# A graph network's edges put in order by source: 391 indirect scatters beside the first experts in place of one-hot products beside the second attention layer

**Profile.** The page is one execution under the profiler, slowest core; times in us unless marked ns, Lnnn a source line. Parts: engine busy times, 40 slices in busy tenths (PEclk is TensorE's granted clock), DMA queues, the critical chain, the costliest instruction groups (busy, mean ns, idle before and its releaser), DMA issues. The chain is left out here.

```text
span 3806.8 us, 48544 instructions
## 1 busy us (share of the span) xinstructions
PE 2709.3 (71%) x12817; PEld 2127.0 (56%) x12818; DVE 2261.8 (59%) x5723; ACT 1247.6 (33%) x3892; POOL 1993.1 (52%) x1742
## 2 busy tenths in 40 slices
PE   2477476776578889988639999997066655655993
PEld 1465354655345556666437889996044433455991
DVE  4488988777658999998852022222555544552337
ACT  0244233443346667776523223332000000112330
POOL 0688865886178878888400011112477777303317
PEclk9567666677789999999759999998588888757995
DMA  3433233332233333333040201111443333314224
GB/s 78 96 83 86 55 70 60 83 86 63 69 90 88 83 78 78 80 83 83 17 145 1 89 26 38 37 37 44 146 145 102 103 103 103 54 34 132 73 63 137
DMA packets 409127, 296.91 MB, mean 78 GB/s; under 512 B 278730, under 2 KB 355425, under 8 KB 408833
## 3 DMA queue, kind: packets, MB, share of 16 engines
q0 software_dynamic: 70576, 196.04, 19.6%
q1 hardware_dynamic: 337828, 97.38, 10.5%
q10 hardware_dynamic: 460, 0.40, 0.0%
HBM read 251.53 MB, written 42.55 MB: 77 GB/s over the span
## 5 line engine op out<-in xcount | busy, mean ns | idle before, releaser
L609 POOL DMA_INDIRECT arena<-table,arena x830 | 901.2, 1086 | 319.8 <-issue 192.1
L796 PE MATMUL bank<-arena 128*128 128x264 f32 x1660 | 597.6, 519 | 141.4 <-POOL arena L620 73.5
L1433 POOL DMA_INDIRECT arena<-token_rows,arena x120 | 137.6, 1146 | 955.7 <-PE bank L1664 463.7
L796 PEld LDWEIGHTS bank<-arena 128*128 128x128 f32 x1660 | 392.5, 251 | 275.5 <-POOL arena L620 92.8
L1926 POOL DMA_INDIRECT arena<-norm_table,arena x415 | 406.2, 979 | 171.1 <-issue 162.5
L620 POOL TENSOR_TENSOR arena<-arena 128x1024 f32<-128x1024 f32 x208 | 400.3, 1926 | 153.5 <-PE bank L796 63.1
L897 DVE TENSOR_TENSOR arena<-arena,bank 128x264 f32 x830 | 355.1, 428 | 121.8 <-DVE arena L897 86.4
L1985 PE MATMUL bank<-arena 128*128 128x258 f32 x830 | 283.4, 500 | 169.9 <-DMA arena<-norm_table,arena 168.2
L1577 PE MATMUL bank<-arena 128*128 128x128 f32 x2816 | 337.9, 276 | 0.2 <-DVE arena L1866 0.2
L2052 DVE TENSOR_TENSOR arena<-arena,bank 128x258 f32 x415 | 176.0, 424 | 271.7 <-PE bank L1985 244.5
L1985 PEld LDWEIGHTS bank<-arena 128*128 128x128 f32 x830 | 193.3, 244 | 250.4 <-DMA arena<-norm_table,arena 214.0
(11 more groups left out here) (293 smaller groups left out, 4231.2 us busy)
## 6 DMA issues: line engine op xcount, KB each, us to landing
arena<-in_L_ffn_w SPq DMA_DIRECT2D x32, 512.0 KB, 7.5
expert_rows<-arena SPq DMA_DIRECT2D x120, 128.0 KB
arena<-table,arena POOLq DMA_INDIRECT x830, 2.9
arena<-in_L_ffn_W1p SPq DMA_DIRECT2D x8, 1024.0 KB, 15.8
arena<-in_L_ffn_W2p SPq DMA_DIRECT2D x8, 1024.0 KB, 11.9
arena<-norm_table,arena POOLq DMA_INDIRECT x415, 2.8
table<-arena SPq DMA_DIRECT2D x48, 132.0 KB, 1.7
token_rows<-arena SPq DMA_DIRECT2D x48, 128.0 KB, 1.7
```

What stands on the lines that cost most here:

```text
L609: g_.indirect_dma_start(out=ring[:, s0 + k, :], out_offset=None, in_=tables[layer], in_offset=bass.IndirectOffsetOnAxis(ap=item_src[:, c:c ...
L796: p.matmul(bank[sum_banks[i % 4]][:, 0:ROW], sum_hot[:, half + k, :], messages[:, half + k, :], start=True, stop=True).then_inc(sums_psum, 1)
```

**Timings so far.**

- time, median of 3: 3791.8 us (3788.29 to 3802.68)
- the profiled execution's own time, its span: 3808.16 us, 3806.8 us
- busy TensorE, VectorE, ScalarE, GpSimd: 71%, 59%, 33%, 52%
- granted TensorE clock, mean: 0.815
- second layer's gathers: 1057.66 to 1819.77 us
- second layer's last multiply on GpSimd ends: 1886.22 us
- first expert tile gathered: from 2227.69 us

**Task.**

```python
def reference(x, src, dst, ...):
    edge_index = jnp.stack([src, dst])
    x = x + _L0_gnn_ref(_layernorm(x), src, dst, ...)   # two attention layers, 8 heads
    x = x + _L0_ffn_ref(_layernorm(x)[None], ...)[0]    # shared expert + top 2 of 8 experts
    x = x + _L1_gnn_ref(_layernorm(x), ..., edge_index) # mean over neighbours
    x = x + _L1_ffn_ref(_layernorm(x)[None], ...)[0]    # top 2 of 16 experts
    return x

def _L1_gnn_ref(x, W1, b1, W2, b2, edge_index):
    dst = edge_index[0]          # the edges' src
    nbr = edge_index[1]          # the edges' dst
    agg = segment_sum(x[nbr], dst, num_segments=n)
    cnt = segment_sum(ones, dst, num_segments=n)
    mean = agg / maximum(cnt, 1.0)[:, None]
    return x @ W1.T + b1 + mean @ W2.T + b2
```

**Patch.** The one-hot inversion goes away. VectorE turns each edge's tile and row into one address, row x 415 + tile. A DRAM buffer of 128 x 415 words is filled with zeros early in the first attention layer. GpSimd then writes the edges' values to their addresses with 391 indirect DMAs, each of 128 words of 4 bytes: 241 of them when it has finished the second attention layer and before it gathers the first expert tile, the other 150 three at a time after the gather of each expert tile from the fifth on. At the start of the neighbour mean SyncE waits until all have landed and loads the list back into SBUF.

```diff
-    edge_to_tile = sbuf("edge_to_tile", [P, N_COL])
-    edge_to_row = sbuf("edge_to_row", [P, N_COL])
+    edge_at = sbuf("edge_place", [P, N_COL], U32)
...
+    sorted_places = dram("sorted_places", (P * NI, 1))
...
         for s in range(NG + LAG + 1):
-            if layer == 1 and s == 0:
-                invert_gpsimd(g_)
...
-            if layer == 1:
-                invert_scalar(a, s)
...
-            else:
-                invert_tensor(p, s)
...
-            else:
-                invert_vector(v, s)
...
+    placed, placed_from = gathered, list(counts)
     FULL = (N_COL - 1) * P
+    PLACE_PER = 3
+    PLACE_FIRST = N_COL - PLACE_PER * (NTILES[0] - 6)

     def sort_sync_begin(q):
         q.wait_ge(sort_ready, SORT_PADDED)
+        q.dma_start(sorted_places.rearrange("(p c) w -> p (c w)", p=P), sorted_value).then_inc(sorted_row_landed, 16)
...
-            split(v, sort_pos, sort_src, edge_to_tile, edge_to_row)
-            vo.wait()
+            split(v, sort_pos, sort_src, sort_to_tile, sort_to_row)
+            vo.wait()
+            vo(v.scalar_tensor_tensor(edge_at, sort_to_row, float(NI), sort_to_tile, ALU.mult, ALU.add))
...
-    def invert_tensor(p, s):
-        for c in columns(s):
-            p.wait_ge(to_row_ready, c + 1)
-            p.wait_ge(to_tile_ready, c + 1)
-            p.matmul(bank[INV][:, 0:NI], to_row[:, c % 8, :], to_tile[:, c % 8, :], start=(c == 0),
-                     stop=(c == N_COL - 1)).then_inc(placed_psum, 1)
+    def place_edges(g, columns):
+
+        for c in columns:
+            n = P if c < N_COL - 1 else E - FULL
+            g.indirect_dma_start(
+                out=sorted_places, out_offset=bass.IndirectOffsetOnAxis(ap=edge_at[0:n, c:c + 1], axis=0),
+                in_=edge_value[0:n, c:c + 1], in_offset=None,
+            ).then_inc(placed[c % 16], 16)
+
+    def sorted_back_sync(q):
+        for i in range(16):
+            q.wait_ge(placed[i], placed_from[i] + 16 * ceil_div(N_COL - i, 16))
+        q.dma_start(sorted_value, sorted_places.rearrange("(p c) w -> p (c w)", p=P)).then_inc(sorted_row_landed, 16)
...
     def experts_gpsimd(g, layer):
         m = spaces[layer]
+        if layer == 0:
+            g.wait_ge(sort_ready, SORT_PLACES)
+            g.wait_ge(sorted_row_landed, 48)
+            place_edges(g, range(0, PLACE_FIRST))
...
+            if layer == 0 and q >= 4:
+                place_edges(g, range(PLACE_FIRST + (q - 4) * PLACE_PER, min(N_COL, PLACE_FIRST + (q - 3) * PLACE_PER)))
...
     def mean_sync(q):
+        sorted_back_sync(q)
         q.wait_ge(pair_added, 2 * NT)
...
+        v.wait_ge(sorted_row_landed, 64)
         vo(v.tensor_scalar(s_loc, sorted_value, -1.0, None, ALU.add))
```

More of the change, by code:

```diff
@@ L432, in build @@
     sort_pos = arena.take(N_COL)
-    sort_void = arena.take(N_COL)
     sort_cmp = arena.take(NIC, NT)
@@ L438, in build @@
     SQ = len(by_source.chunks)
[L440 to L444, removed]
+    sort_to_tile, sort_to_row = sort_tile, sort_dst.bitcast(F32)
+    arena.used = max(arena.used, ring_end[1])
     weights_landed = sem("gat_weights_landed")
@@ L1108, in build @@
     sort_ready = sem("sort_vector")
-    SORT_PADDED, SORT_MEMBERS, SORT_TILES, SORT_PLACES = 2, 2 + SQ, 3 + SQ, 4 + SQ
+    SORT_PADDED, SORT_MEMBERS, SORT_TILES, SORT_PLACES = 3, 3 + SQ, 4 + SQ, 5 + SQ
     sort_in_landed = sem("sort_edges_landed")
     sorted_row_landed = sem("sorted_tile_row_landed")
-    to_row_ready = sem("to_row_ready")
-    to_tile_ready = sem("to_tile_ready")
-    placed_psum = sem("edges_placed")
+    placed, placed_from = gathered, list(counts)
     FULL = (N_COL - 1) * P
+    PLACE_PER = 3
+    PLACE_FIRST = N_COL - PLACE_PER * (NTILES[0] - 6)
     def sort_sync_begin(q):
         q.wait_ge(sort_ready, SORT_PADDED)
+        q.dma_start(sorted_places.rearrange("(p c) w -> p (c w)", p=P), sorted_value).then_inc(sorted_row_landed, 16)
         for whole, to in ((dr["src"], sort_src), (dr["dst"], sort_dst)):
@@ L1127, in sort_sync_end @@
             q.dma_start(sorted_tile.rearrange("(c p) -> p c", p=P), sort_tiles_i).then_inc(sorted_row_landed, 16)
-        q.wait_ge(sorted_row_landed, 16)
+        q.wait_ge(sorted_row_landed, 32)
         q.dma_start(sorted_tile_row, sorted_tile[0:NI].unsqueeze(0)).then_inc(sorted_row_landed, 16)
@@ L1140, in sort_vector @@
         if z == 0:
+            v.memset(sorted_value, 0.0).then_inc(sort_ready, 1)
             v.memset(sort_src[:, N_COL - 1:N_COL], 1 << 20).then_inc(sort_ready, 1)
@@ L1154, in sort_vector @@
             vo(v.tensor_copy(sort_tile, sort_src))
-            vo.wait()
-            vo(v.tensor_scalar(sort_void, sort_tile, float(NT), None, ALU.is_ge))
         if 1 <= z <= SQ:
@@ L1169, in sort_vector @@
             vo.wait()
-            vo(v.tensor_tensor(sort_pos, sort_pos, sort_void, ALU.subtract))
+            split(v, sort_pos, sort_src, sort_to_tile, sort_to_row)
             vo.wait()
-            split(v, sort_pos, sort_src, edge_to_tile, edge_to_row)
-            vo.wait()
+            vo(v.scalar_tensor_tensor(edge_at, sort_to_row, float(NI), sort_to_tile, ALU.mult, ALU.add))
             bucket_tiles(v, by_source, NI, sort_cmp, sort_tiles_f, sort_tiles_i).then_inc(sort_ready, 1)
             v.memset(x[:, NT - 1, :], 0.0).then_inc(sort_ready, 1)
-    def columns(s):
-        return range((s - 1) * INV_PER, min(N_COL, s * INV_PER)) if s else ()
@@ L1304, in build @@
     spaces = [expert_space(0, 0, None), expert_space(1, after_w1, w1_next)]
+    for c_ in range(N_COL):
+        counts[c_ % 16] += 16
     x_ready = sem("x_after_attention")
@@ L2021, in mean_vector @@
         sums_flat = sums.rearrange("p a b -> p (a b)")
-        v.wait_ge(sorted_row_landed, 32)
         vo.wait()
```

**Estimate beforehand.** GpSimd was taken to bound the second attention layer: 38 us from its pace plus 7 us from early gathers, less 3 us for small delays, about 42 us saved, giving 3750 us, range 3715 to 3795.

**Effect.** The kernel now needs 1.3% less time.

The kernel after the change takes 3751.0 us (median of 4, 3745.95 to 3759.2) beside 3797.2 us for the kernel before on the same chip (median of 4): a ratio of 0.9873, 95% interval 0.9828 to 0.9918. The profiled executions have spans of 3747.6 and 3806.8 us.

The account below looks back on a forecast made before the run.

Parts of the forecast that it names:

- GpSimd sets the pace, and only its slowdown comes back: Second attention layer: GpSimd leads at 7.57 us a group against 7.14 in the first layer; 88 groups return 38 us.
- The gathers ahead of the first multiply: Second attention layer, before GpSimd's first multiply: an estimated further 7 us saved.
- Neither is the bound: Second attention layer: the removed 235.4 us of VectorE and 307.5 us of TensorE do not come back as such.
- The lower TensorE clock costs nothing: Second attention layer: a granted clock of 0.73 instead of 0.94 costs nothing as long as GpSimd leads.
- The scatters fit: GpSimd's 341.5 us idle before the expert tiles holds 241 scatters (301 us); 150 more, three a tile, leave TensorE undisturbed.
- 40 us of slack: GpSimd's idle time before the first expert tile: room left after the first 241 scatters, priced as gathers.
- The way to the other side: Single-word scatters cost 2 us: 241 take 482 us, first expert tile 141 us later, about 3890 us; slower, chance 0.12.
- small delays: Allowance of 3 us taken off the gain, stated after the list's load back, which hides behind half the tiles.

**Why the prediction was right, and where its reasons were not.**

The main cause of the gain: VectorE's 391 comparisons are gone from the second attention layer. Put back alone, with a result that nobody reads, they raise the time from 3751.0 to 3787.4 us and the layer (from its first gather to the end of its last multiply on GpSimd) from 777.9 to 821.9 us, 44.0 of the 50.7 us by which the change shortened it. ScalarE's matrices and TensorE's products put back without them cost nothing: 3745.5 us. Within the layer the comparisons alone bring back 27.7 of the 40.4 us saved between the first multiply and the last gather, and make the tail behind the last gather 10.9 us longer, where the change had saved 3.0. With all three parts back the stretch in between is 36.0 us longer, so beside the comparisons the other two seem to have a share of some 8 us (one trace each). A group is four gathers and one multiply of GpSimd.

1. **GpSimd sets the pace, and only its slowdown comes back: right.** The prediction took 7.57 us a group with the products and 7.14 us without, from the first layer, and counted 38 us. The two traces showed 7.56 and 7.10 us, and 40.4 us from the first multiply to the last gather. The gathers ahead of the first multiply gave 7.3 us; 7 us had been estimated. Reading the bound engine's pace from another stretch of the same loop, and not the removed 235 us of VectorE or 308 us of TensorE, is what made the sum hold.

2. **"Neither is the bound" was too simple.** So the prediction said of VectorE and TensorE. For TensorE's own work it was true: with the products back it was busy 550.5 us of 605 and GpSimd kept its pace. For VectorE it was not. In the 605 us that all traces were compared in, VectorE waited 4 us for TensorE, while TensorE waited for VectorE (20.2 us for a step of the segment maximum, 14.2 us for the comparisons, 10.3 us for the additions), and GpSimd's multiplies idled 14.6 us, nearly all of it for TensorE's sums. The larger half of GpSimd's loss was in the gathers, 1063 ns instead of 996 ns. Gathers and idle time come back with VectorE's comparisons alone (1052 ns, and 9.6 us), and neither with the parts of ScalarE and TensorE. The prediction read the slowdown's size correctly and left its cause open.

3. **Not a price per comparison.** The comparisons over 207 columns instead of 415 cost nothing at all: 3737.7 us and 7.03 us a group. The traces show why the gathers became longer: in the timeline the full comparisons fill VectorE's step up to the end of GpSimd's multiply, and VectorE's own 128x512 comparison (the one-hot matrices of four items) then runs just as the next gather begins. Before the change 62 gathers of 320 ran beside it for over 0.4 us, at 1.37 us, and with full comparisons put back 60 of 326, at 1.34 us; after the change it was 45 of 341, at 1.02 us, and over 207 columns 25 of 343, at 0.96 us. All other gathers took 0.98 to 0.99 us in all four. That the loss begins where VectorE's steps of a group, with the time in which GpSimd stops them, no longer fit into GpSimd's 7.1 us is a reading of these runs; only the two widths were run. Placed behind the segment maximum, the full comparisons held GpSimd's multiplies (2127 ns instead of 1927) and its gathers less (1025 ns instead of 1052), and the time was 3803.4 us. Written to PSUM they left the gathers short (980 ns), but took 712 ns each instead of 490, and the multiplies waited 109.8 us for the sums: 3885.3 us. How much of the time would come back if only the 128x512 comparison were moved, or only TensorE's sums came earlier, stays open: no run changed one without the other. The half-width run's ratio to the kernel before, 0.9844 (0.9821 to 0.9866), overlaps that of the kernel after the change, 0.9873 (0.9828 to 0.9918), so that it is faster still is not shown; its traced gathers are 978 ns against 996 ns.

4. **The lower TensorE clock costs nothing: no run contradicts it.** The granted clock of the stretch fell from 0.94 to 0.71, a mean between the levels of 1.2 and 2.4 GHz, with TensorE busy 452 us of 605 instead of 531. With the products back, but not the comparisons, it is 0.97, at the same 7.10 us a group. The layer is then 4.9 us shorter, 4.2 of them ahead of the first multiply and behind the last gather, but that cannot be put down to the clock: with half-width comparisons the clock was 0.71 as well, and the layer was shorter still (769.3 against 773.0 us, one trace each).

5. **The scatters fit: right, with less room than was said.** A scatter of 128 single words has a median of 970 ns on GpSimd, where 950 ns had been taken from the gathers, but the 241 in front took 1.32 us each with the issue time, 318 us instead of 301. The prediction left 40 us of slack; 22.5 us of it remained. Beside the expert tiles, with three scatters each, TensorE lost nothing (340 of 340 us busy), and a kernel that does products and scatters takes 3793.4 us, a ratio of 0.9984 (0.9961 to 1.0008) to the one with products alone. The way to the other side, 2 us a scatter, didn't come about.

6. **The sum.** 42 us were forecast: 38 + 7, less 3 for small delays that did not come. The layer gave 50.7 us in the two traces, and the medians of the runs differ by 46.2 us, with an interval of 31 to 65 us worked out from the ratio's 0.9918 and 0.9828. The forecast is inside it; which of 42 and 51 is nearer cannot be told from the times.

**What to carry to other kernels.**

When side work leaves a loop, don't add up its busy time: take the pace of the engine that leads, and find a stretch of the same loop without the side work to read what that pace is when left alone. Here 235 us of VectorE and 308 us of TensorE were worth some 50 us, 40 of them the difference in pace. An engine with a high busy share that hardly waits for anybody may be a second bound even where another engine leads, but its busy time doesn't say so: at 550 us busy of 605 VectorE slowed GpSimd, at 542 us it did not. Look at what the leader waits for and at which of its instructions last longer, and beside what. Work that has to go somewhere belongs in a long wait of the engine that can do it, with its length checked against that wait.

**What the runs showed of the hardware.**

A comparison over 415 columns from SBUF to SBUF took 458 ns at least, and one over 207 columns 351 ns: 107 ns for 208 columns. To PSUM the 415 columns took 675 ns at least. Put back at the start of each step, the SBUF form was stretched to 2.81 us at most, and all 28 of over 1 us overlapped one of GpSimd's multiplies of 1.93 us; the PSUM form never took more than 717 ns. From 1155 to 1760 us, the gathers that ran beside it for over half of their time, and clear of VectorE's 128x512 comparison, took 1001 ns on average in the SBUF form (71 gathers) and 946 ns in the PSUM form (75).

The Trainium skill, page "SBUF — State Buffer", section "Who interferes with whom", says that only the pair of SBUF ports that VectorE and GpSimd share makes them contend, as an exclusive lock; that VectorE's tensor_scalar, copy and cast can enter a two-port mode, in which they contend with GpSimd; and that a DMA that seems stalled by VectorE was issued by GpSimd, which lacked port time to write its descriptors. This case's traces agree, in both directions: comparisons (tensor_scalar) held to 2.81 us by multiplies, gathers 1001 instead of 946 ns beside comparisons.

VectorE's own 128x512 comparison, which reads two tensors in SBUF, shows the other form of this in the kernel after the change (ns min/median/max):

```profile
L844 DVE TENSOR_TENSOR arena<-iota_free,arena x86: 559/894/3141, 1156.4 to 1759.9; 128x512 f32<-128x512 f32 x85, 128x384 f32<-128x384 f32 x1
```

It takes up to 3.14 us, and all 42 of over 1 us overlapped a multiply. The same section says that an operation with two SBUF inputs contends with a GpSimd instruction that reads SBUF; the trace agrees with that as well. After the change this costs GpSimd nothing that the trace shows: its multiplies idle 1.5 us in 605.

It also held gathers, and for longer than the 391 comparisons did. In the kernel before, the 53 gathers of over 1.3 us took up to 1.80 us and ended 0.81 to 0.86 us after the 128x512 comparison that they overlapped, itself 0.67 to 0.69 us long; the median gather of the kernel after the change took 0.95 us.
